# The local softmax of a vision tower in two parts, six patches and three, with another scratch buffer for the weights' absolute values and a new order of steps

### Which function is being tuned?

```python
pe = conv(pixel_values, conv_w, stride 14)              # 2x2 regions of 3x3 patches per image
grid = pe.reshape(b, C, h, 3, h, 3)
red = grid.mean(axis=(3, 5))...                         # one mean per region
win = grid...reshape(b, hw, 9, C)                       # its nine patches
q = (_ln(red) @ la_wq)...                               # 8 heads of 32
k_, v_ = (_ln(win) @ la_wkv)...
attn = softmax(einsum('bhnd,bhnkd->bhnk', q * scale, k_), axis=-1)   # over the nine patches
agg = einsum('bhnk,bhnkd->bhnd', attn, v_)
local_out = red + agg @ la_proj_w + la_proj_b
...                                                     # class token by global attention over local_out
patch_out = local_out @ mod_w + mod_b
```

```python
scale = 1.0 / clip(mean(abs(w)), 1e-05)
wq = clip(round(w * scale), -1.0, 1.0) / scale
```

### What was edited?

The scores of the first six patches of a half stay in `sc`; `late` holds the last three, and ahead of them the maximum of the six. The six are shifted by their own maximum, exponentiated and divided by their sum (es, ea on ScalarE, ed), their weighed values (ew) are added up (et) and put into the slot of the sixth value. When the last three are scored (sc for two, sl for one), a second softmax over four entries, the first six as one entry of them (ls, eb on ScalarE, ld), weighs that slot and the last three values and adds them up (agg). The six-patch part waits for six patches, and kv.9 to kv.13 wait for ew instead of agg. absB writes its unused output over `cw_sb`, the convolution's weights, instead of over `kvb`, and loses its wait for the second `agg`. The statistics of `lo` are a step of their own (lost). The lists of all four engines and the fillers are new. The diff, its lists cut to their first part, and without renamed table entries and the list of GpSimd:

```diff
@@ -25,6 +25,8 @@
 DEPTH = [(c * P, min((c + 1) * P, CONV_K + 4)) for c in range(CK)]
 NPATCH = 9
 NT = 2 * NPATCH
+
+EARLY = 6
 LH, LD = 8, 32
 HH = 8
 HD = 16
@@ -60,48 +62,48 @@
 TENSOR_ORDER = steps("""
-    cv.0 cv.1 cv.2 cv.3 cv.5 cv.4 cv.6 cv.7 cv.10 cv.8 cv.11 cv.15 cv.12 cv.16 cv.20 cv.17 cv.21 conv.10 cv.22
-    cv.13 cv.9 conv.9 T.0 cv.18 cv.14 cv.23 conv.12 T.1 cv.19 T.2 cv.24 conv.15 T.3 conv.11 sumA.0 kv.0 conv.13
-    T.4 kv.1 conv.14 kv.2 qT.0 T.5 kv.3 q.0 kv.4 T.6 kv.5 T.7 kv.6 T.8 kv.7 T.9 kv.8 T.10 kv.9 clsT.0 conv.16
-    T.11 T.12 conv.17 T.13 gq.0 kv.10 aggT.0 T.14 T.15 proj.0 kv.11 loT.0 kv.12 mod.0 qT.1 kv.13 lnloT.0 q.1
-    kv.14 xT0.0 kv.15 qkv0.0 T.16 qkv0.1 T.17 kv.16 kv.17 yT0.0 ao0.0 xTm.0 gu.0 rt.0 gu.1 aggT.1 proj.1 gu.2
-    loT.1 hT.0 mod.1 lnloT.1 gu.3 hT.1 gs.0 dn.0 xT0.1 qkv0.2 hT.2 qkv0.3 pT.0 gv.0 gu.4 sumB.0 dn.1 hT.3 fold.0
...
+    cv.0 cv.1 cv.2 cv.3 cv.5 cv.4 cv.6 cv.10 cv.7 cv.11 cv.8 cv.15 cv.12 cv.16 cv.9 cv.13 cv.20 cv.17 cv.21
+    cv.18 cv.22 conv.10 cv.14 cv.23 conv.9 cv.19 T.0 conv.12 sumA.0 conv.15 T.1 cv.24 T.2 conv.11 kv.0 T.3
+    conv.13 kv.1 T.4 conv.14 T.5 kv.2 conv.16 T.6 kv.3 qT.0 kv.4 T.7 q.0 clsT.0 T.8 kv.5 T.9 kv.6 T.10 kv.7 T.11
+    kv.8 gq.0 kv.9 conv.17 T.12 kv.10 T.13 kv.11 aggT.0 proj.0 T.14 T.15 loT.0 kv.12 qT.1 mod.0 kv.13 q.1
+    lnloT.0 kv.14 T.16 xT0.0 qkv0.0 qkv0.1 kv.15 kv.16 T.17 yT0.0 kv.17 ao0.0 xTm.0 gu.0 rt.0 gu.1 aggT.1 proj.1
+    gu.2 hT.0 loT.1 gu.3 mod.1 hT.1 lnloT.1 gu.4 gs.0 xT0.1 dn.0 qkv0.2 hT.2 qkv0.3 gv.0 pT.0 dn.1 hT.3 sumB.0
+    dn.2 hT.4 fold.0 dn.3 cls.0 dn.4 yT0.1 ao0.1 xT0.2 xT1.0 qkv0.4 xTm.1 qkv1.0 gu.5 qkv1.1 rt.1 gu.6 hT.5
...
 SCALAR_ORDER = steps("""
-    cp.0 cp.1 cp.2 conv.10 conv.9 T.0 cp.3 T.1 conv.12 abs0.0 T.2 cp.4 conv.15 T.3 conv.11 T.4 conv.13 kv.0 kv.1
-    conv.14 qT.0 kv.2 T.5 kv.3 kv.4 T.6 q.0 kv.5 T.7 T.8 kv.6 T.9 kv.7 kv.8 T.10 exp.0 clsT.0 conv.16 T.11 T.12
-    T.13 gq.0 conv.17 aggT.0 kv.9 T.14 kv.10 T.15 loT.0 lon.0 kv.11 kv.12 qT.1 kv.13 n0.0 q.1 lnloT.0 kv.14
-    xT0.0 kv.15 qkv0.0 T.16 qkv0.1 T.17 exp0.0 kv.16 kv.17 yT0.0 exp.1 nm.0 xTm.0 gu.0 rexp.0 aggT.1 absB.0
-    absB.1 gu.1 loT.1 lon.1 hT.0 gu.2 lnloT.1 gu.3 n0.1 hT.1 xT0.1 gexp.0 absB.2 qkv0.2 absB.3 qkv0.3 absB.4
-    absB.5 hT.2 exp0.1 gu.4 tern.0 fold.0 hT.3 tern.1 hT.4 tern.2 yT0.1 tern.3 n0.2 xT0.2 n1.0 xT1.0 nm.1 qkv0.4
...
+    cp.0 cp.1 conv.10 cp.2 cp.3 abs0.0 conv.9 conv.12 T.0 conv.15 cp.4 conv.11 T.1 T.3 kv.0 conv.13 T.2 T.4 kv.1
+    conv.14 T.5 kv.2 conv.16 kv.3 qT.0 T.6 kv.4 q.0 T.7 kv.5 T.8 T.9 kv.6 ea.0 clsT.0 kv.7 absB.0 kv.8 T.10
+    absB.1 kv.9 gq.0 eb.0 T.11 T.12 conv.17 T.13 kv.10 aggT.0 absB.2 absB.3 loT.0 kv.11 T.14 qT.1 lon.0 kv.12
+    kv.13 q.1 lnloT.0 n0.0 kv.14 xT0.0 T.15 qkv0.0 ea.1 qkv0.1 T.16 exp0.0 kv.15 T.17 yT0.0 kv.16 kv.17 absB.4
+    absB.5 nm.0 eb.1 xTm.0 gu.0 rexp.0 aggT.1 gu.1 gu.2 loT.1 hT.0 lon.1 gu.3 hT.1 lnloT.1 n0.1 xT0.1 gexp.0
+    gu.4 qkv0.2 hT.2 qkv0.3 hT.3 exp0.1 tern.0 fold.0 hT.4 tern.1 tern.2 yT0.1 tern.3 tern.4 n0.2 n1.0 xT0.2
...
 VECTOR_ORDER = steps("""
-    stat.1 stat.0 stat.2 clst.0 stat.5 stat.10 norm.0 stat.4 cln.0 stat.3 norm.2 stat.9 stat.6 norm.1 norm.10
-    stat.7 norm.3 norm.4 stat.12 norm.9 sclA.0 stat.11 qst.0 stat.8 norm.7 norm.12 norm.11 intA.1 stat.15
-    stat.13 qn.0 norm.5 lap.0 norm.6 stat.14 norm.8 intA.0 sc.0 norm.14 norm.13 sc.1 sc.2 shift.0 div.0 weigh.0
-    agg.0 norm.15 qst.1 stat.16 lo.0 G.0 stat.17 qn.1 lap.1 tr.0 norm.16 norm.17 sc.3 sc.4 s0.0 s0.1 shift0.0
-    div0.0 v0.0 v0.1 sc.5 att0.0 shift.1 div.1 weigh.1 agg.1 rmax.0 a.0 pick.0 lo.1 a.1 tr.1 a.2 gshift.0 a.3
-    gdiv.0 s0.2 s0.3 gval.0 shift0.1 sclB.0 div0.1 a.4 v0.2 v0.3 clr.0 moe.0 att0.1 s0.4 s1.0 shift0.2 rmax.1
...
+    stat.0 stat.3 clst.0 stat.2 stat.5 stat.4 stat.7 norm.0 norm.3 norm.4 stat.1 stat.9 sclA.0 norm.1 norm.2
+    stat.10 intA.0 norm.5 stat.15 qst.0 stat.8 stat.12 stat.6 stat.13 norm.6 norm.9 intA.1 norm.7 stat.11 norm.8
+    stat.14 cln.0 norm.11 qn.0 norm.13 norm.10 norm.12 norm.15 stat.16 lap.0 norm.16 sc.0 norm.14 sc.1 es.0 ed.0
+    ew.0 sc.2 sl.0 ls.0 et.0 ld.0 agg.0 qst.1 lo.0 stat.17 lost.0 qn.1 lap.1 tr.0 norm.17 G.0 sc.3 sc.4 es.1
+    s0.0 ed.1 s0.1 shift0.0 div0.0 v0.0 v0.1 ew.1 sc.5 att0.0 sl.1 ls.1 et.1 ld.1 agg.1 rmax.0 a.0 pick.0 lo.1
+    lost.1 a.1 a.2 tr.1 gshift.0 a.3 gdiv.0 a.4 s0.2 s0.3 gval.0 shift0.1 sclB.0 div0.1 v0.2 v0.3 clr.0 moe.0
...
@@ -109,8 +111,8 @@
 
 
 WARM = {
-    ("cv", 1): 4, ("xTm", 0): 11, ("xT0", 2): 2, ("xT1", 0): 2, ("xT1", 2): 9, ("yT1", 1): 5, ("yT1", 2): 11,
-    ("fg", 1): 2, ("fT", 2): 7,
+    ("cv", 1): 4, ("cv", 10): 2, ("aggT", 0): 3, ("xTm", 0): 10, ("xT0", 2): 4, ("xT1", 2): 9, ("yT1", 1): 8,
+    ("yT1", 2): 10, ("fT", 2): 1,
 }
 
 
@@ -231,7 +233,8 @@
         q_sb = sb("q_sb", [P, 2, C])
         kvb = sb("kvb", [P, 6 + NPATCH, C])
         prod = sb("prod", [P, NPATCH + 1, C])
-        sc = sb("sc", [P, NPATCH, LH])
+        sc = sb("sc", [P, EARLY, LH])
+        late = sb("late", [P, 1 + NPATCH - EARLY, LH])
         msum = sb("msum", [P, 2, LH])
         agg = sb("agg", [P, C])
         aggT = sb("aggT", [P, KC, P])
@@ -290,7 +293,7 @@
         hm, hqT = views(prod[:, :, :].rearrange("p t n -> p (t n)"), (2, INNER), (NI, P, BF16))
         (rot,) = views(gprod[:, :, :].rearrange("p c n -> p (c n)"), (2, 2 * HH, HD))
         (junk_a,) = views(att[:, :], (3 * KC * C, BF16))
-        (junk_b,) = views(kvb[:, :, :].rearrange("p i n -> p (i n)")[:, T * 3 * P + T * P:], (2 * INNER, BF16))
+        (junk_b,) = views(cw_sb[:, :, :].rearrange("p c n -> p (c n)"), (INNER, BF16))
         gateq = ffq_sb[:, 0, :].rearrange("p (c n) -> p c n", c=KC)
         upq = ffq_sb[:, 1, :].rearrange("p (c n) -> p c n", c=KC)
         downq = ffq_sb[:, 2, :].rearrange("p (c n) -> p c n", c=NI)
@@ -804,9 +807,12 @@
             def tile_kv(i):
                 b = filled("kv", i)
                 if i >= 6:
-                    ac.wait_ge(scored, i // 3 - 1)
-                if i >= NPATCH:
+                    done = i // 3 - 1
+                    ac.wait_ge(scored, done + done // 3)
+                if i >= NPATCH + EARLY - 1:
                     ac.wait_ge(agg_ready, 1)
+                elif i >= NPATCH:
+                    ac.wait_ge(weighed, 1)
                 k, v = i % 6, 6 + i % NPATCH
                 copy(kvb[:, k:v + 1:v - k, :], bank[b][:, :].rearrange("p (a n) -> p a n", a=2)).then_inc(free[b], 1)
 
@@ -829,9 +835,13 @@
                 b = filled("q", w)
                 ac.activation(q_sb[:, w, :], bank[b][:, 0:C], ACT.Copy, scale=float(C) ** -0.5).then_inc(free[b], 1)
 
-            def exp_local(w):
-                ac.wait_ge(local_arg, w + 1)
+            def exp_early(w):
+                ac.wait_ge(local_arg, 2 * w + 1)
                 ac.activation(sc[:, :, :], sc[:, :, :], ACT.Exp).then_inc(local_exp, 1)
+
+            def exp_late(w):
+                ac.wait_ge(local_arg, 2 * w + 2)
+                ac.activation(late[:, :, :], late[:, :, :], ACT.Exp).then_inc(local_exp, 1)
 
             def normalise(key, o, i, r=P):
 
@@ -880,11 +890,9 @@
 
             def abs_b(u):
                 k, half = u // 2, u % 2
-                if u == 0:
-                    ac.wait_ge(agg_ready, 2)
                 ac.wait_ge(ld_ff[k], 16)
                 ac.wait_ge(abs_done, 2 + u)
-                ac.activation(junk_b[:, 0:INNER], ffw_sb[:, k, half * INNER:(half + 1) * INNER], ACT.Abs,
+                ac.activation(junk_b[:, :], ffw_sb[:, k, half * INNER:(half + 1) * INNER], ACT.Abs,
                               accum_out=wsum[:, 2 + u:3 + u]).then_inc(abs_done, 1)
 
             def ternary(n):
@@ -1195,47 +1203,79 @@
                 ve.tensor_reduce(G[:, :, :], gprod[:, :, :].rearrange("p c (h d) -> p c h d", d=LD), AX.X,
                                  ALU.add).then_inc(g_ready, 1)
 
+            def score_patches(i, n, to):
+
+                read("kv", i + n - 1)
+                a, k = prod[:, EARLY:EARLY + n, :], i % 6
+                link(ve.tensor_tensor(a, kvb[:, k:k + n, :], bc(q_sb[:, i // NPATCH, :], 1, n), ALU.mult))
+                ve.tensor_reduce(to, a.rearrange("p t (h d) -> p t h d", d=LD), AX.X, ALU.add).then_inc(scored, 1)
+                ve.wait_ge(scored, i // 3 + 1 + i // NPATCH + (n == 1))
+
             def window_scores(g):
-                w, t0 = g // 3, 3 * (g % 3)
-                for i in (3 * g + 1, 3 * g + 2):
-                    read("kv", i)
+                w, part = g // 3, g % 3
                 read("q", w)
-                k0 = 3 * (g % 2)
-                link(ve.tensor_tensor(prod[:, t0:t0 + 3, :], kvb[:, k0:k0 + 3, :], bc(q_sb[:, w, :], 1, 3), ALU.mult))
-                ve.tensor_reduce(sc[:, t0:t0 + 3, :], prod[:, t0:t0 + 3, :].rearrange("p t (h d) -> p t h d", d=LD),
-                                 AX.X, ALU.add).then_inc(scored, 1)
-                ve.wait_ge(scored, g + 1)
-
-            by_head = sc[:, :, :].rearrange("p t h -> p h t")
-
```

(108 more changed lines are left out.)

23 lines of the change are left out of this document (13 added, 10 removed).

### What did one profiled run look like?

How to read it: one execution, slowest core, us unless ns; L and a number is a source line. 1 busy time by engine, 2 the same in 40 slices (tenths; PEclk the granted TensorE clock), 3 DMA queues, 4 the chain that set the end, 5 groups by cost and what they waited for, 6 DMA issues and landing times.

```text
span 208.1 us, 3205 instructions
## 1 busy us (share of the span) xinstructions
PE 187.7 (90%) x1061; PEld 109.9 (53%) x1061; DVE 128.9 (62%) x332; ACT 107.2 (51%) x239; POOL 69.1 (33%) x142
## 2 busy tenths in 40 slices
...
DMA packets 5406, 18.82 MB, mean 90 GB/s; under 512 B 816, under 2 KB 2368, under 8 KB 4160
## 3 DMA queue, kind: packets, MB, share of 16 engines
...
HBM read 18.31 MB, written 0.33 MB: 90 GB/s over the span
## 4 chain that ended last, share of the span: by engine, by line
PE 65%; DVE 13%; DMA 8%; ACT 4%; POOL 3%; issue 3%; SPq 1%; DVEq 0%; POOLq 0%; ACTq 0%
PE bank L417 54%; DMA x_sb<-in_xk 8%; PE bank L422 4%; PE bank L456 3%; SPq L378 1%; PE bank L667 1%; DVE stats L1154 1%; DVE prod L1224 1%; ACT pe L769 1%; DVE hmx L1449 1%; DVE prod L1204 1%; DVE sc L1205 1%; PE bank L434 1%; ACT kvb L769 1%; POOL rstd L1055 1%
## 5 line engine op out<-in xcount | busy, mean ns | idle before, releaser
L417 PE MATMUL bank<-tw,lnT 128*128 128x512 f32 x72 | 33.9, 595 | 0.0
L456 PE MATMUL bank<-cw_sb,x_sb 128*64 128x256 f32 (+1 forms) x180 | 22.5, 401 | 5.7 <-DMA x_sb<-in_xk 5.7
L417 PE MATMUL bank<-gu_sb,pe 128*128 128x512 f32 (+1 forms) x80 | 24.8, 499 | 0.6 <-ACT pe L769 0.6
L1154 DVE BATCH_NORM_STATS2 stats<-pe 128x6 f32<-128x256 f32 x18 | 7.4, 412 | 28.3 <-ACT pe L769 28.3
L1055 POOL TENSOR_TENSOR rstd<-veps,nhalf 128x1 f32<-128x1 f32 (+1 forms) x35 | 22.4, 639 | 2.9
L1054 POOL TENSOR_SCALAR veps<-mv 128x1 f32<-128x1 f32 (+1 forms) x35 | 9.5, 272 | 41.4 <-DVE mv L1155 41.2
L417 PE MATMUL bank<-cw_sb,x_sb 128*64 128x256 f32 (+1 forms) x180 | 21.3, 382 | 0.3 <-ACT pe L769 0.3
L783 ACT ACTIVATE lnT<-bank,fc 128x128 f32<-128x128 f32 x36 | 14.4, 456 | 10.8 <-PE bank L422 9.4
L456 PEld LDWEIGHTS bank<-cw_sb,x_sb 128*64 128x64 f32 (+1 forms) x180 | 12.8, 144 | 13.3 <-issue 6.4
L769 ACT ACTIVATE kvb<-bank 128x512 f32<-128x512 f32 (+1 forms) x23 | 13.0, 572 | 10.5 <-PE bank L417 10.5
L417 PEld LDWEIGHTS bank<-tw,lnT 128*128 128x128 f32 x72 | 12.7, 190 | 9.7 <-issue 9.5
...
## 6 DMA issues: line engine op xcount, KB each, us to landing
...
gu_sb<-in_moe_gu SPq DMA_DIRECT2D x2, 1024.0 KB, 16.1
...
tw<-in_tokw SPq DMA_DIRECT2D x1, 1024.0 KB, 22.5
x_sb<-in_ffg SPq DMA_DIRECT2D x1, 1024.0 KB, 5.1
x_sb<-in_ffu SPq DMA_DIRECT2D x1, 1024.0 KB, 9.8
x_sb<-in_ffd SPq DMA_DIRECT2D x1, 1024.0 KB, 11.8
```

What stands on the lines that cost most here:

```text
L417: return te.matmul(o, l, r, start=(c == 0), stop=(c == n - 1))
L456: last = te.matmul(bank[b][v * NB:(v + 1) * NB, cols], xs[0:r, c, v, t, 0, :], cw_sb[0:r, c, :], start=(c == 0 and t % 2 == 0), stop=(c == ...
L1154: link(ve.bn_stats(stats[0:r, i, :], src))
```

### How fast was the old version?

| what | us |
|---|---|
| time before, median of 3 runs | 209.65 (209.60 to 210.06) |
| the profiled execution's own time | 210.05 |
| its span in the trace | 208.1 |
| TensorE matmuls busy | 187.7 (90%) |
| VectorE busy | 128.9 (62%) |
| ScalarE busy | 107.2 (51%) |
| GpSimd busy | 69.1 (33%) |

### What was predicted before the run?

TensorE was taken to bound the kernel where the change acts. A 9 us delay less 2.5 us given back made 216.2 us; 0.8 us for granted clock made it 217.0, range 213.0 to 221.0.

### Did it help?

The kernel now needs 4.4% more time.

The changed kernel takes 218.92 us (median of 4 runs, 218.18 to 219.68) where the kernel before takes 209.62: a ratio of 1.0439, 95% interval 1.0395 to 1.0484. It is slower by 4.4%; the prediction was 217.0. The profiled execution took 219.68 us, with a span of 217.2.

A forecast was written before the change was run, and what follows sets the result against it.

The forecast's parts named there:

- 7.9 us for TensorE's wait: After conv.17, ahead of T.12: TensorE idles from 74.4 to about 82.3 us, as T.12 needs T.10's bank.
- the first term: From conv.17 to the transpose of lo: absB.0's wait for its weights makes that transpose 9 us late, at about 90.0.
- The 1.4 us forecast for T.13's bank: Behind T.12: absB.1, kv.9, gq, an exponential and T.11 hold T.13's bank back by about 1.4 us.
- The softmax gives little: First half, ahead of the transpose of agg: TensorE waited only 0.67 us there, so splitting the softmax can save little.
- 1.5 us of gain in the stretch before the first expert matmuls: At 98 to 112 us: shorter VectorE work before agg and ao0.0's attention step starting without kv.17 save 1.5 us.
- The gain later on: ScalarE's later, busy stretch: taking six passes of absolute values out of it saves 1 us.
- The 0.8 us added for it: Behind TensorE's long idle gap before T.12: it may also cost granted clock, for which 0.8 us is added.

### Why was the prediction right, and which of its terms were not?

**The cause of the 4.4%.** ScalarE works off its list in order. The change put the first sum of absolute values (absB.0) behind the eviction of kv.7 and ahead of those of kv.8 and T.10, but the weights that it reads are loaded into the convolution's input buffer, and that load is issued only when conv.17 is done. In the trace after, the load is issued at 72.16 us and ScalarE has waited 11.00 us when it lands; TensorE stands 7.33 us before T.12, which needs T.10's bank. The prediction said so, with 7.9 us for TensorE's wait; it did not have that VectorE also stands, 9.92 us, for the keys of kv.8. With the six sums put back in their old places, and all else of the change kept, the kernel took 210.31 us, against 209.52 for the kernel before in the same comparison and 218.92 for the whole change. With only absB.0 moved early in the kernel before, softmax in one part, it took 218.21 us, and the transpose of lo came 7.91 us later than in the kernel before. The cause is shown from both sides.

**The size of the first term.** Forecast was 9 us of delay at the transpose of lo. It was 7.9 (80.78 us before, which the forecast read as 80.9, and 88.69 after), and two parts of the working were off against each other. The hole ended 2.9 us sooner: TensorE finished conv.17 at 72.05 and not at 74.4, and the load landed 4.8 us after its issue, not 5.1, so that T.12 ran at 79.38 and not at 82.3. Why the new order reached conv.17 so early stays open. Behind T.12 it took longer, 9.3 us to the transpose of lo for the 7.7 forecast. The 1.4 us forecast for T.13's bank, held by absB.1, did not show as a wait of its own: at half speed TensorE came to T.13 only at 83.28 us, and with 28 filler matmuls in the hole it waited there 0.45. What bounded this stretch was agg, a path that the sum did not have: VectorE had waited 9.92 us for kv.8 and delivered agg only at 85.63 us, and the transpose followed at 86.03.

**The softmax gives little where it was expected to give little.** TensorE had waited 0.67 us for the first agg before the change. With the sums back in place, the softmax in two parts shortened the way from the last scores' first product to the end of agg from 10.0 us (67.00 to 77.01) to 6.9 (69.14 to 76.04), and the time was that of the kernel before within its interval (1.0017, 0.9984 to 1.0050). TensorE had had other work in that gap. The first part did gain a little: in that trace the transpose of lo came at 79.53 us for 80.78, 1.25 earlier, whether by the softmax or by the new orders is not separated. The later stretches took it back, 0.8 us in the way from ao0.0 to xTm.0, 1.2 behind it and 0.4 to the end.

**The step that failed: 1.5 us of gain in the stretch before the first expert matmuls.** It was a loss of 2.2 us. VectorE's attention step did come free of the eviction of kv.17 (it began 1.14 us after ao0.0, for 1.30 before), though on TensorE the matmuls of kv.17 now stand right ahead of ao0.0. But from the projection ao0.0 to the transpose xTm.0 it took 5.22 us instead of 4.46 (106.92 to 112.14; before, 99.02 to 103.48): the three-patch addition of the early sum (0.95 us on VectorE) now runs beside GpSimd's shift of one element per row, which took 1.09 us for 0.27. TensorE waited 1.96 us there instead of 0.91, and behind it the granted clock was 0.69 and 0.72 instead of 1.00, so that the way from xTm.0 to the transpose of the second agg took 6.63 us instead of 5.20. With that addition one step later (and the sums in their old places) the shift took 0.27 us again, the wait was 1.14 and the clock 1.00. With seven more fillers in the hole, the 6.63 us became 4.96 in the profiled execution; its kernel's time, 218.17 us for 218.92, is no clear gain.

**The gain later on.** Forecast was 1 us from taking the sums out of ScalarE's busy stretch. From the transpose of the second agg to yT1.1, a transpose of the rotary attention's output (118.77 to 192.48 us), it was 73.7 us in three kernels with the sums early (73.71, 73.72, 73.73), and 74.53 and 74.58 in two with the sums late and the other lists as changed: a gain of 0.8 us. The rest of the new orders, for which the forecast had no term, made this stretch longer than before (72.80 us) all the same, by 0.9 net, and the last one, to the end of the span, shorter by 1.9 (26.62 us before, 24.72 after).

**The clock.** The 0.8 us added for it was a guess at one place and it fell in two. Behind the 7.33 us hole the granted clock was 0.50, the lower of its two levels, and kv.10 and the matmuls of that stretch ran at half speed; yet with TensorE kept busy through the hole by fillers the transpose of lo came only 0.37 us earlier, and the time was not clearly lower (219.35 us, 218.65 without the longest of its four runs, for 218.92). Behind the second hole the low clock cost about 1.4 us (6.63 less 5.20) in the profiled execution.

**The sum by the trace** is then 7.9 for the first hole, 0.8 for the stretched shift, 1.4 for the clock behind it, and 1.0 given back after that (99.42 us to the end before, 98.43 after; 0.9 lost and 1.9 gained): 9.1 us, the difference of the two spans, 217.2 and 208.1. The forecast had the cause and its main path right, but that 217.0 came so near to 218.92 was in part luck, since two errors stood against each other: the first hole was put 1.1 us too high, and the later stretch with the clock 2.9 us too low (a gain of 0.7 was forecast, 1.5 less 0.8, and 2.2 was lost). The 1 us for the later gain met the 1.0 measured only because a loss and a gain without a term of their own came to about the same.
